# Context product from two packed transposes, and a variance by ScalarE, in a decoder block on one core

## The edit

Rows of the attention are written twice side by side, so that two transposes give 122 partitions: all 81 rows, and 41 of them again. Of the copied rows those marked by `sign_s` keep the rounded value, and the others are replaced by the rest, so that two products over 3*81 - 122 = 121 and 122 partitions do the work of three. The context rows are laid out in the same manner by the host and padded to 128 partitions. The sum of the second norm's rows comes from the addition that forms them, DVE scales it, and ScalarE squares the centred rows and sums them. `AH` is CW + (CW + 1) // 2 = 122 with CW = 81. The orders of all engines are new in the step, the seam and the last tiles.

```diff
-        cv = sb("cv", [CW, B, D], F32)
+        cv = sb("cv", [P, B, D], F32)
+        sign_s = sb("sign_s", [P, 2], F32)
-        cvh, cvl = R[0:CW, 2], R[0:CW, 3]
-        aTh, aTl = (R[0:CW, 4, n, 0:2 * P].rearrange("p (s n) -> p s n", s=2) for n in range(2))
+        va, vb = R[0:AH, 2], R[0:AH, 3]
+        cvx = yo[:, 0:B, :]
+        aT = R[0:AH, 4, :, 0:2 * P].rearrange("p s (a n) -> p s a n", a=2)
+        squares = rope_s.rearrange("p a t i -> p (a t i)")
+        attT = psAT[0:AH, :].rearrange("p (a b n) -> p a b n", a=2, b=2)[:, :, 0, :]
...
+                act.activation(va[:, n, :], cv[0:AH, n, :], ACT.Copy)
+                act.wait_ge(w_in["cx"], 16)
+                split_hi(vb[:, n, :], cvx[0:AH, n, :], "cvh_set")
...
+            def second_variance(t):
+                act.wait_ge(s["mean2_set"], t + 1)
+                act.activation(squares, q_x[:, t, :], ACT.Square, bias=st[:, 1, t % 4, 5:6], scale=D ** -0.5,
+                               accum_out=st[:, 1, t % 4, 1:2]).then_inc(s["stats2"], 1)
...
-                split_hi(aTh[:, t % 2, :], psAT[0:CW, 0:P], "aTh_set")
+                split_hi(aT[:, t % 2], attT, "aTh_set")
...
-                dve.tensor_tensor(q_x[:, t, :], xin[:, t % 2, :], psO[:, :], ALU.add).then_inc(s["x1_set"], 1)
+                dve.tensor_tensor_reduce(out=q_x[:, t, :], in0=psO[:, :], in1=xin[:, t % 2, :], scale=1.0, scalar=0.0,
+                                         op0=ALU.add, op1=ALU.add, accum_out=st[:, 1, t % 4, 0:1])\
+                    .then_inc(s["x1_set"], 1)
+
+            def second_mean(t):
...
+                dve.tensor_scalar(st[:, 1, t % 4, 5:6], st[:, 1, t % 4, 0:1], -D ** -1.5, None, ALU.mult)\
+                    .then_inc(s["mean2_set"], 1)
...
-                dve.scalar_tensor_tensor(att[:, t % 2, :], expd, sm_[:, t % 4, 6:7], gau[:, t % 2, :],
+                dve.scalar_tensor_tensor(att[:, t % 2, :].rearrange("p (a n) -> p a n", a=2),
+                                         expd.unsqueeze(1).broadcast_to([P, 2, CW]), sm_[:, t % 4, 6:7],
+                                         gau[:, t % 2, :].unsqueeze(1).broadcast_to([P, 2, CW]),
                                          ALU.mult, ALU.mult).then_inc(s["a_set"], 1)
...
-                split_lo(aTl[:, t % 2, :], psAT[0:CW, 0:P], aTh[:, t % 2, :], "aTl_set")
+                dve.scalar_tensor_tensor(aT[:, t % 2], f32(aT[:, t % 2]), sign_s[0:AH, 0:1], attT, ALU.mult, ALU.add)\
+                    .then_inc(s["aTl_set"], 1)
...
-                pe.transpose(psAT[0:CW, 0:P], att[:, t % 2, :], id_s[:, :]).then_inc(s["P5_done"], 1)
+                pe.transpose(attT[:, 0, :], att[:, t % 2, 0:AH], id_s[:, :])
+                pe.transpose(attT[:, 1, :], att[:, t % 2, 2 * CW - AH:2 * CW], id_s[:, :]).then_inc(s["P5_done"], 1)
...
-                product(psW[:, :], lambda _: aTh[:, t % 2, :], lambda _: aTl[:, t % 2, :],
-                        lambda _: cvh[:, n, :], lambda _: cvl[:, n, :], 1).then_inc(s["P6_done"], 1)
+                pe.matmul(psW[:, :], aT[0:3 * CW - AH, t % 2, 0, :], va[0:3 * CW - AH, n, :], start=True, stop=False)
+                pe.matmul(psW[:, :], aT[:, t % 2, 1, :], vb[:, n, :], start=False, stop=True).then_inc(s["P6_done"], 1)
...
             def b_step(i):
+                if has(i, 3):
+                    context_product(i - 3)
                 if has(i, 1):
                     score_product(i - 1)
...
-                if has(i, 2):
-                    context_product(i - 2)
```

More of the change, by code:

```diff
@@ L41, in decoder_kernel @@
     PH = wp_T.shape[2]
-    CW = ctx_nat.shape[1]
+    CW = positions.shape[2]
+    AH = CW + (CW + 1) // 2
     CP = ctx_T.shape[3]
-    SQ = ctx_nat.shape[1] - 2 * WINDOW
+    SQ = CW - 2 * WINDOW
     T = S // P
@@ L154, in decoder_kernel @@
         expd = psAT[:, P:P + CW]
+        attT = psAT[0:AH, :].rearrange("p (a b n) -> p a b n", a=2, b=2)[:, :, 0, :]
         w_in = {n: sem(f"in_{n}") for n in
-                (*(f"{w}{c}" for w in ("wq", "wk") for c in range(DC)), "wv", "wo", "wa", "wp", "vp", "rhs", "rope", "pos", "mask", "id", "cT", "cn")}
+                (*(f"{w}{c}" for w in ("wq", "wk") for c in range(DC)), "wv", "wo", "wa", "wp", "vp", "rhs", "rope", "pos", "mask", "id", "cT", "cn", "cx", "sign")}
         xa_in = [sem("xa_in0"), sem("xa_in1")]
@@ L315, in b_step @@
             def b_step(i):
+                if has(i, 8):
+                    store(i - 8)
                 if has(i, 5):
                     row_transposes(i - 5)
-                if has(i, 7):
-                    store(i - 7)
                 if has(i, -2):
@@ L484, in b_step @@
             def b_step(i):
+                if has(i, -4):
+                    head_products(i + 4)
+                if has(i, 7):
+                    column_scales(i - 7)
                 if has(i, 3):
                     norm_scale(3, i - 3, 0, "y8_set", i - 6)
+                if has(i, -3):
+                    normalise_q(i + 3)
                 if has(i, 7):
                     output(i - 7)
-                if has(i, -3):
-                    normalise_q(i + 3)
                 if has(i, 0):
                     norm_scale(2, i, 0, "e_set", i - 3)
[L493 to L496, removed]
             def seam():
                 k_rope(NT - 1)
+                x_lo(NT - 1)
                 q_rope(NT - 2)
-                x_lo(NT - 1)
                 q_rope(NT - 1)
@@ L822, in b_step @@
             def b_step(i):
-                if has(i, 2):
-                    distances(i - 2)
+                if has(i, 3):
+                    attT_out(i - 3)
+                if has(i, 7):
+                    row_scale(i - 7)
+                if has(i, 1):
+                    x1T_out(i - 1)
                 if has(i, 5):
@@ L832, in b_step @@
                     exponent(i - 2)
[L833 to L838, removed]
+                if has(i, 2):
+                    gauss(i - 2)
                 if has(i, 4):
@@ L841, in b_step @@
                 if has(i, 1):
[L842 to L846, removed]
+                    hidden(i - 1)
                 if has(i, -2):
@@ L849, in b_step @@
                 if has(i, 0):
-                    x1T_out(i)
+                    second_variance(i)
+                if has(i, 1):
+                    half_tanh(i - 1)
+                if has(i, 1):
+                    score_scale(i - 1)
+                if has(i, 1):
+                    position(i - 1)
             def seam():
+                k_hi(NT - 1)
+                q_out(NT - 2)
                 m_hi(0, 0, psX)
-                q_out(NT - 2)
-                k_hi(NT - 1)
                 m_hi(0, 1, psT)
@@ L859, in seam @@
                 qT_hi(0)
-                q_out(NT - 1)
                 m_hi(0, 2, psK)
                 m_hi(0, 3, psQ)
+                context_hi(0)
+                q_out(NT - 1)
+                context_hi(1)
                 qT_hi(1)
                 ksum_out(1, psQ)
-                context_hi(0)
+                m_hi(1, 0, psY[0])
+                x1T_out(0)
                 qT_hi(2)
-                x1T_out(0)
-                m_hi(1, 0, psY[0])
-                context_hi(1)
                 m_hi(1, 1, psY[1])
+                second_variance(0)
+                qT_hi(3)
+                hidden(0)
                 m_hi(1, 2, psY[2])
-                hidden(0)
                 m_hi(1, 3, psY[3])
@@ L875, in seam @@
                 position(0)
-                x1T_out(1)
-                qT_hi(3)
                 score_scale(0)
+                second_variance(1)
             def drain():
+                x1T_out(NT - 5)
+                attT_out(NT - 7)
                 distances(NT - 6)
+                row_scale(NT - 11)
                 gauss(NT - 6)
-                row_scale(NT - 11)
                 quantise(NT - 9)
@@ L886, in drain @@
                 integers(NT - 9)
+                qT_hi(NT - 2)
+                last_norm(NT - 8)
                 hidden(NT - 5)
-                last_norm(NT - 8)
+                row_scale(NT - 10)
+                half_tanh(NT - 5)
                 attT_out(NT - 6)
-                half_tanh(NT - 5)
                 position(NT - 5)
+                score_scale(NT - 5)
+                distances(NT - 5)
+                second_variance(NT - 4)
                 x1T_out(NT - 4)
-                distances(NT - 5)
-                score_scale(NT - 5)
-                qT_hi(NT - 2)
+                quantise(NT - 8)
+                integers(NT - 8)
+                exponent(NT - 5)
                 gauss(NT - 5)
[L897 to L901, removed]
+                last_norm(NT - 7)
                 hidden(NT - 4)
-                last_norm(NT - 7)
+                second_variance(NT - 3)
                 half_tanh(NT - 4)
+                qT_hi(NT - 1)
+                attT_out(NT - 5)
                 position(NT - 4)
                 row_scale(NT - 9)
-                attT_out(NT - 5)
                 distances(NT - 4)
```

(165 more changed lines are left out.)

118 lines of the change are left out of this document (60 added, 58 removed).

## The program it belongs to

```python
x = x + attn(layernorm(x), Wq, Wk, Wv, Wo)
c_t = layernorm(x)                          # the second norm: mean and variance of each row
hid = tanh(c_t @ W_p.T)
p_t = 77 * sigmoid(hid @ V_p.T)
window = clip(int(p_t) - 2 + arange(4), 0, 76)
qw = ctx[window]
scores = einsum('btwq,cq,btc->btw', qw, W_a, c_t)
a_t = softmax(scores) * exp(-(window - p_t)**2 / 2)
x = x + einsum('btw,btwq->btq', a_t, qw)    # the context product
x = x + quantised_product(layernorm(x), rhs)
```

## Baseline

| quantity | value |
|---|---|
| time, median of 3 runs | 528.49 us (527.97 to 529.94) |
| profiled execution, its own time | 528.68 us |
| its span in the profile | 526.6 us |
| PE busy | 519.1 us (99%) |
| DVE busy | 455.6 us (87%) |
| ACT busy | 289.4 us (55%) |
| POOL busy | 412.2 us (78%) |

### Its profile

The page is one execution under the profiler, slowest core; times in us unless marked ns, Lnnn a source line. Parts: engine busy times, 40 slices in busy tenths (PEclk is TensorE's granted clock), DMA queues, the critical chain, the costliest instruction groups (busy, mean ns, idle before and its releaser), DMA issues. The chain is left out here.

```text
span 526.6 us, 9384 instructions
## 1 busy us (share of the span) xinstructions
PE 519.1 (99%) x2516; PEld 419.0 (80%) x2531; DVE 455.6 (87%) x1098; ACT 289.4 (55%) x680; POOL 412.2 (78%) x519
## 2 busy tenths in 40 slices
PE   8999999999999999999999999999999999999996
PEld 7788888888878888888887788888888888888752
DVE  5998988898788868898987689999999999999985
ACT  6343332433555323424333356877777777778884
POOL 3688978877667769888786745699999999998775
PEclk9999999999999999999999999999999999999999
DMA  7236211218112112212110011133333333333323
GB/s 279 86 94 229 80 62 59 80 41 278 46 40 82 40 45 76 72 50 81 40 41 20 4 43 57 41 82 102 100 102 100 102 101 103 101 101 98 102 73 120
DMA packets 41487, 45.44 MB, mean 86 GB/s; under 512 B 21305, under 2 KB 21689, under 8 KB 41435
## 3 DMA queue, kind: packets, MB, share of 16 engines
q1 hardware_dynamic: 41435, 44.85, 27.5%
HBM read 32.90 MB, written 8.39 MB: 78 GB/s over the span
## 5 line engine op out<-in xcount | busy, mean ns | idle before, releaser
L1531 PE MATMUL bank<-wqh,R 128*128 128x512 f32 x384 | 131.8, 404 | 0.1
L1531 PE MATMUL bank<-wkh,R 128*128 128x512 f32 x384 | 130.5, 401 | 0.3 <-DVE wkl L972 0.3
L1531 PE MATMUL bank<-R 128*128 128x512 f32 (+1 forms) x480 | 121.2, 394 | 0.3 <-DVE R L972 0.2
L1531 PEld LDWEIGHTS bank<-R 128*128 128x128 f32 (+1 forms) x480 | 90.0, 188 | 22.2 <-DVE R L972 1.6
L1531 PEld LDWEIGHTS bank<-wqh,R 128*128 128x128 f32 x384 | 72.3, 188 | 18.4 <-DVE wql L972 0.5
L1531 PEld LDWEIGHTS bank<-wkh,R 128*128 128x128 f32 x384 | 72.5, 189 | 17.9 <-issue 0.5
L554 ACT ACTIVATE R<-yo 128x512 fp32r<-128x512 f32 x32 | 20.2, 632 | 114.2 <-PE bank L1531 112.9
L378 POOL TENSOR_TENSOR R<-yo,R 128x512 fp32r<-128x512 f32 x32 | 41.5, 1298 | 51.9 <-ACT R L554 51.9
L1531 PE MATMUL bank<-wkl,R 128*128 128x512 f32 x192 | 76.2, 397 | 0.0
L1531 PE MATMUL bank<-wql,R 128*128 128x512 f32 x192 | 75.9, 395 | 0.0
L368 POOL TENSOR_TENSOR F<-F 128x256 f32<-128x256 f32 x64 | 58.0, 906 | 10.1 <-DVE F L1010 6.7
(11 more groups left out here) (134 smaller groups left out, 1033.0 us busy)
## 6 DMA issues: line engine op xcount, KB each, us to landing
xin<-in_x SPq DMA_DIRECT2D x64, 256.0 KB, 2.7
yo<-in_x_T SPq DMA_DIRECT2D x32, 256.0 KB, 2.8
out<-yo SPq DMA_DIRECT2D x29, 256.0 KB, 2.3
wo_s<-wo_s SPq DMA_TRANSPOSE x108, 2.3
q_x<-in_wk SPq DMA_DIRECT2D x4, 256.0 KB, 3.9
q_x<-in_wq SPq DMA_DIRECT2D x4, 256.0 KB, 6.0
q_x<-in_rhs_T SPq DMA_DIRECT2D x1, 1024.0 KB, 5.4
q_x<-in_wa_T SPq DMA_DIRECT2D x1, 1024.0 KB, 7.6
```

The costliest lines, as they stand in the source:

```text
L1531: last = pe.matmul(ps, a(c), m(c), start=opens and c == 0 and k == 0, stop=closes and c == n - 1 and k == 2)
```

## Measured

Faster: a run takes 0.64% less time than it did.

The kernel took 525.23 us (median of 6 runs, 524.60 to 525.67) against 528.61 us before (6 runs): a ratio of 0.9936, 95% interval 0.9922 to 0.9949, or 3.4 us less. The profiled execution took 525.32 us with a span of 522.6 us; that of before had a span of 526.6 us.

What follows compares the result with a forecast made beforehand. TensorE was taken to bound the second half; about 0.127 us saved in each of 28 tiles gives 3.6 us off the 528.61 us before, less some tenths lost in the tail: 525.1 us predicted, range 523.2 to 529.3.

Steps and rivals of the forecast that it cites:

- The price of a product less a transpose: TensorE's queue, each steady tile: one 512-column matmul less (0.236 us), one 128-column transpose more (0.109 us), saving about 0.127 us.
- The number of tiles: Second half: some 28 tiles run in the steady manner at 6.60 us each, so the savings give 3.6 us.
- the step that failed: Changed orders let the context product wait a step longer, covering the longer way through transposed rows; no time priced.
- the wider small operations: In the tail, where TensorE isn't full, they add some tenths of a microsecond.
- a net 0.3 us less in each tile: DVE, from 6.1 us a tile: loses a 0.672 us statistics pass with its aggregation, gains small scaling and doubled widths.
- the rival: ScalarE, some 95% busy, holds back transposed query or context rows 0.2 us beyond each tile's saving: near 532 us; slower: 0.14.

## Afterwards

### Why the prediction was right, and where its sum was not

The forecast was 525.1 us with a range of 523.2 to 529.3, and the kernel takes 525.23, 3.4 us less than before. **The main cause is that TensorE, which was busy for 139.41 of 140 us in the steady tiles, has less to do there.** One 512-column product less and one 128-column transpose more (the packing), with the rest of the change, take 0.12 us off each tile (6.48 us against 6.60), 2.28 us over the 19 tiles between 7 and 26. With the packing undone and all else kept, the kernel took 527.64 us, and 2.5 of the 3.4 us were gone by the ratios to the kernel before (0.9984 against 0.9936). With a third product put back by force, it took 531.83 us, 0.227 us more for each steady tile, which is nearly the whole pitch of one such matmul (the time from one to the next): nothing else hid it. **But the packing doesn't bring this gain by itself.** Alone, under the old orders, it gave 1.1 us (527.54 us); the new orders and the variance on ScalarE without it gave 0.9 us; all together give 3.4.

**The price of a product less a transpose** was put at 0.236 - 0.109 = 0.127 us, from the pitches of runs of equal matmuls. Before against after it measured 0.12; with the packing alone a step of TensorE fell from 6.60 to 6.46 us, 0.14; with the packing undone in the kernel after it rose from 6.48 to 6.57, 0.09. The size is right within that spread. On an engine without idle time the pitch and not the duration (0.40 us) is what a removed matmul gives back.

**The number of tiles** was the term of the sum that was mis-sized. The forecast multiplied the saving of a tile by 28, as if that many ran in the steady manner. The trace of before has 21 steps of 6.60 us on the average, from tile 7 to tile 28, which make 2.5 us and not 3.6. The rest of the 3.4 us came from the first and last tiles, where the new orders act and the forecast had priced no gain. So the exact number is luck in part: a gain that wasn't foreseen made up for tiles that weren't there.

**The first and last tiles** hold the step that failed. The forecast gave the new orders one task, to let the context product wait a step longer, and put no time on them; the wider small operations were to add some tenths of a microsecond to the tail. The steady tiles don't need the new orders: with both parts of the change under the orders of before they take 123.12 us by TensorE's marks, as in the kernel after. But the stretch behind tile 26 then took 54.06 us, in the kernel before 51.57, and the whole kernel 528.79 us, no gain at all (ratio 1.0002, 0.9991 to 1.0012). So the new orders are worth as much as the whole result, 3.5 us, once both parts are in. With the variance left on DVE they are still worth 2.4 us (525.75 us with them and 527.54 without, by the ratios). With only the tail's orders put back into the kernel after it took 527.52 us: 1.7 us of it, by the ratios. The waits show why: with the old tail TensorE stood still for 2.9 us, 1.5 of them for the attention row and its transposed copies from DVE; with the new one for 1.4 us, 0.5 of them for DVE.

**DVE** was forecast to get a net 0.3 us less in each tile, as a reason why the rest can follow. It fell by 0.2 us (from 129.55 to 127.20 us of 140, in tiles of 6.60 and 6.48 us), but this wasn't needed: with the packing kept and the variance back on DVE the kernel took 525.75 us, ratio 0.9934 (0.9919 to 0.9949), the same as with it on ScalarE. DVE was then busy for 147.11 of 150 us, and the only wait of TensorE in those 150 us that the profile shows was one of 0.35 us for a DMA.

**ScalarE** was the rival: some 95% busy and in order, it would hold TensorE back by 0.2 us more than is saved in each tile, near 532 us. (0.2 us in each of 28 tiles would be 5.6 us, so 534.) It was busy for 129.10 of 140 us (92%), and in the steady tiles it delayed nothing. Under the orders of before the variance on ScalarE does cost time: 528.79 us with it, 527.54 without. Most of that lies behind tile 26, where the stretch takes 54.06 against 52.42 us and TensorE's waits are 2.9 against 2.0 us. So the rival had a true core, in the tail, and not in each tile.

**What stays open:** which of the moved operations in the seam and the first tiles makes the 1.4 us between the two sets of orders up to tile 7. A wait of TensorE for the attention row of 0.36 us is one part, in the kernel with the old orders; the rest wasn't isolated. Nor were the last 0.9 us of the tail's 2.4, nor the cause of the waits for a DMA in the steady tiles where the variance is on DVE (0.60 us under the old orders, 0.35 under the new).

### What to carry to other kernels

- Where one engine is full, price a change by the pitch of what leaves its queue and of what enters it, and multiply only by the steps in which that engine has no idle time. Count those in the trace.
- A load of 92 to 98% on another engine is no bound as long as nobody waits for it. The list of waits says so, and the share of busy time doesn't.
- Take the marks that split a kernel's time from the engine that sets the pace. On an engine that is behind its work they show its lag: here they put a loss of 0.9 us into first tiles that had lost nothing.
- In the first and last steps of a pipeline, longer small operations and an extra one can cost time that the full steps hide, unless the order is chosen anew. Here that was worth the whole gain, so a structural change judged under its old orders would have looked nearly useless.

### What the runs showed of the hardware

- With the variance back on DVE, that engine was busy for 147.11 of 150 us, in a fixed order and tied to the others by semaphores, and the profile shows no wait of TensorE for it in that stretch.
- The addition that also sums its rows took 0.691 us, against 0.688 for the plain one in the kernel before, and the sum costs only its read of 0.083 us. On ScalarE the read of a sum took 0.191 us, beside a pass of 0.713.
- Transposes with 122 columns of weights followed each other at 0.11 us, as those with 128 did, and products over 121 and 122 partitions at 0.24, as those over 81.
